# Message sums, norm and router products: separate passes made one unrolled stage

**Profiler page.** One profiled execution on the slowest core, in us unless ns is written; L12 is line 12 of the kernel. 1 busy time (PEld: TensorE's weight loads), 2 busy tenths in 40 slices (PEclk: granted clock), 3 DMA queues, 4 the chain that ended last, 5 costly groups with the idle time before them and its releaser, 6 DMA issues. The chain is left out here.

```text
span 4862.9 us, 87580 instructions
## 1 busy us (share of the span) xinstructions
PE 4101.7 (84%) x23459; PEld 3447.7 (71%) x23459; DVE 3064.7 (63%) x6591; ACT 1645.3 (34%) x3824; POOL 2078.6 (43%) x2100
## 2 busy tenths in 40 slices
PE   7499999999999972998996777777764799999994
PEld 3399999999999962997885766666663466666662
DVE  4588888888888875555334233333214676777778
ACT  2244444444444434553221000000002456666651
POOL 0144444444444411000001777777760455545562
PEclk9799999999999985998998566666655899999997
DMA  3256555555555520002444333333330222222225
GB/s 88 73 167 168 167 167 166 169 166 168 166 168 166 168 57 13 18 10 65 152 151 130 105 105 105 104 105 105 105 97 11 53 61 53 59 53 61 48 43 120
DMA packets 228580, 505.54 MB, mean 104 GB/s; under 512 B 54790, under 2 KB 96796, under 8 KB 222155
## 3 DMA queue, kind: packets, MB, share of 16 engines
q0 software_dynamic: 116736, 313.66, 23.2%
q1 hardware_dynamic: 93237, 156.24, 11.8%
q10 hardware_dynamic: 18432, 33.56, 2.5%
HBM read 432.27 MB, written 71.01 MB: 103 GB/s over the span
## 5 line engine op out<-in xcount | busy, mean ns | idle before, releaser
L584 POOL DMA_INDIRECT big<-table,e_idx x784 | 763.8, 974 | 973.6 <-DVE e_idx L673 440.5
L937 POOL DMA_INDIRECT big<-table,e_idx x784 | 745.1, 950 | 945.4 <-DVE e_idx L973 706.8
L955 PE MATMUL psum<-e_near_hot,big 128*128 128x64 f32 x3136 | 601.0, 372 | 277.2 <-issue 191.3
L2232 POOL DMA_INDIRECT g_S<-gsrc,g_idx x512 | 551.0, 1076 | 590.4 <-DVE g_idx L2240 445.5
L955 PEld LDWEIGHTS psum<-e_near_hot,big 128*128 128x128 f32 x3136 | 578.5, 283 | 310.3 <-issue 225.0
L651 ACT ACTIVATE e_hT_hi<-psum 128x256 fp32r<-128x256 f32 x784 | 302.0, 385 | 897.8 <-PE psum L603 897.7
L681 DVE TENSOR_TENSOR big<-psum,big 128x512 f32<-128x512 f32 x784 | 539.7, 688 | 40.6 <-PE psum L603 27.2
L2440 PE MATMUL psum<-big 128*125 128x500 f32 x1024 | 510.9, 603 | 31.4 <-DVE big L2286 30.5
L997 DVE TENSOR_TENSOR big<-big,psum 128x128 f32 x196 | 56.6, 289 | 661.9 <-PE psum L955 603.6
L615 PE MATMUL psum<-e_w_hi,e_hT_lo 128*128 128x256 f32 x1568 | 443.2, 283 | 0.0
L615 PE MATMUL psum<-e_w_lo,e_hT_hi 128*128 128x256 f32 x1568 | 441.4, 282 | 0.0
(11 more groups left out here) (364 smaller groups left out, 8597.0 us busy)
## 6 DMA issues: line engine op xcount, KB each, us to landing
big<-in_attr_t SPq DMA_DIRECT2D x392, 128.0 KB, 3.7
big<-gpart ACTq DMA_DIRECT2D x128, 256.0 KB
big<-table,e_idx POOLq DMA_INDIRECT x1568, 2.8
table<-C SPq DMA_DIRECT2D x26, 896.0 KB
table<-n_rows SPq DMA_DIRECT2D x24, 896.0 KB
experts<-big SPq DMA_DIRECT2D x15, 560.0 KB
big<-experts SPq DMA_DIRECT2D x3, 2800.0 KB
g_S<-gsrc,g_idx POOLq DMA_INDIRECT x512
```

The source lines that it names most:

```text
L584: pool.indirect_dma_start(G[:, j % 2, q, :], None, table, bass.IndirectOffsetOnAxis(idx[:, j, q:q + 1], 0)).then_inc(s[f"G_in{j % 2}{q}"], 16)
L937: pool.indirect_dma_start(G[:, j % n, q, :], None, c.table1, bass.IndirectOffsetOnAxis(idx[:, j, q:q + 1], 0)).then_inc(s[f"G_in{j % n}"], 16)
L955: last = pe.matmul(acc[:, b, :], G[:, j % n, q, b * 128:(b + 1) * 128], onehot[:, q, :], start=q == 0 and (b == 0 or s is sems[1]), stop=q ...
L2232: pool.indirect_dma_start(S[:, j, q, :], None, c.gsrc, bass.IndirectOffsetOnAxis(idx[:, j, 0, q:q + 1], 0)).then_inc(w_in[j], 16)
```

**Starting point.**

| what | before |
|---|---|
| median of 3 runs | 4858.88 us |
| the profiled execution | 4864.8 us, span 4862.9 us |
| TensorE (PE) busy in the span | 4101.7 us, 84% |
| VectorE (DVE) busy | 3064.7 us, 63% |
| ScalarE (ACT) busy | 1645.3 us, 34% |
| mean granted TensorE clock | 0.86 |

**Task.**

```python
xn = _layernorm(x)
# layer 0: agg = segment_sum(gate * core, dst); out = layernorm(agg + xn) * gamma + beta
x = x + gnn0(xn, ...) + mix0(xn, ...)          # mix0: xn @ mix + mix_c here
x = x + moe0(layernorm(x))                     # router: layernorm(x) @ router_w.T, 8 experts
xn = _layernorm(x)
x = x + gnn1(xn, ...) + mix1(xn, ...)          # segment_sum of relation messages
x = x + ffn1(layernorm(x))                     # router: layernorm(x) @ W_gat, 16 columns
```

**Change tried.**

`stage_sum` and the `stage_norm` that followed it become one stage, `stage_close`, in both layers. It is written out over all 25 tiles without loops. The fold is cut into five pieces; TensorE reads `c.agg` and `c.CT` directly; beta and the mixing block's constant come into the product as a row of ones times a constant row; statistics, square root, factors and the multiplications by gamma go by groups of five; TensorE's program alternates the sums of a later tile (ten ahead in the first layer, five in the second) with the turning of an earlier one and its router products. The normed rows go straight to `c.C`, the turned ones straight to `c.CT`, by ScalarE; VectorE copies the products out by groups. The semaphore release between the two stages is gone.

```diff
-def stage_sum(c, tag, first):
...
+class LayerStats:
...
+    def moments(self, dve, row, t):
+        dve.bn_stats(self.raw[:, t, :], row).then_inc(self.measured, 1)
+    def spread(self, dve, g):
+        rows = slice(g * GROUP, (g + 1) * GROUP)
+        even, odd, sq_even, sq_odd = (self.raw[:, rows, n] for n in (1, 4, 2, 5))
+        both, gap, var = (a[:, rows] for a in (self.both, self.gap, self.var))
+        dve.wait_ge(self.measured, (g + 1) * GROUP)
+        dve.tensor_tensor(both, even, odd, ALU.add)
+        dve.tensor_tensor(var, sq_even, sq_odd, ALU.add)
+        self.step(dve, dve.tensor_tensor(gap, even, odd, ALU.subtract))
+        self.step(dve, dve.tensor_tensor(gap, gap, gap, ALU.mult))
+        dve.scalar_tensor_tensor(out=var, in0=gap, scalar=D / 4.0, in1=var, op0=ALU.mult, op1=ALU.add).then_inc(
+            self.var_ready, 1)
+    def root(self, act, g, eps):
+        rows = slice(g * GROUP, (g + 1) * GROUP)
+        act.wait_ge(self.var_ready, g + 1)
+        act.activation(self.var[:, rows], self.var[:, rows], ACT.Sqrt, scale=1.0 / D, bias=eps).then_inc(self.std_ready, 1)
+    def factors(self, dve, g):
+        rows = slice(g * GROUP, (g + 1) * GROUP)
+        dve.wait_ge(self.std_ready, g + 1)
+        self.step(dve, dve.reciprocal(self.rstd[:, rows], self.var[:, rows]))
+        dve.scalar_tensor_tensor(out=self.shift[:, rows], in0=self.both[:, rows], scalar=-0.5, in1=self.rstd[:, rows],
+                                 op0=ALU.mult, op1=ALU.mult).then_inc(self.ready, 1)
+    def normalize(self, act, out, row, t):
+        if t % GROUP == 0:
+            act.wait_ge(self.ready, t // GROUP + 1)
+        return act.activation(out, row, ACT.Identity, scale=self.rstd[:, t:t + 1], bias=self.shift[:, t:t + 1])
+def stage_close(c, tag, first, w_in, n):
...
+        def sums(t):
+            return c.ps[t % SUMS]
+        def turned_bank(t):
+            return c.ps[4 + t % 2][:, 0:KB * TP]
+        def products(g):
+            return c.ps[6 + g % 2][0:TP, 0:GROUP * n].rearrange("p (u n) -> p u n", u=GROUP)
...
+            @block.vector
+            def _(dve):
+                def fold(g):
+                    cols = c.agg[:, :, g * GC:(g + 1) * GC]
+                    dve.tensor_tensor(cols, cols, c.agg[:, :, WRAP + g * GC:WRAP + (g + 1) * GC], ALU.add).then_inc(s["folded"], 1)
+                def add_sums(g):
+                    for t in tiles(g):
+                        dve.wait_ge(s["summed"], t + 1)
+                        if first:
+                            dve.tensor_tensor(c.C[:, t, :], c.C[:, t, :], sums(t)[0:TP, 0:D], ALU.add).then_inc(s["c_added"], 1)
+                            dve.tensor_tensor(c.X[:, t, :], c.X[:, t, :], sums(t)[0:TP, D:2 * D], ALU.add).then_inc(s["added"], 1)
+                            dve.wait_ge(s["c_added"], t + 1)
+                            inner.moments(dve, c.C[:, t, :], t)
+                        else:
+                            dve.tensor_tensor(c.X[:, t, :], c.X[:, t, :], sums(t)[0:TP, 0:D], ALU.add).then_inc(s["added"], 1)
+                            if t % GROUP:
+                                dve.wait_ge(s["added"], t + SUMS)
+                                outer.moments(dve, c.X[:, t - 1, :], t - 1)
+                    if not first:
+                        dve.wait_ge(s["added"], t + SUMS + 1)
+                        outer.moments(dve, c.X[:, t, :], t)
+                    (inner if first else outer).spread(dve, g)
+                def close(g):
+                    dve.wait_ge(s["scaled"], (g + 1) * GROUP)
+                    if g == 0:
+                        dve.wait_ge(s["loaded"], 16 * n_loads)
+                    dve.tensor_tensor(grouped(c.C, g), grouped(c.C, g), bc(gb[:, 0, :], 1, GROUP), ALU.mult).then_inc(s["centred"], 1)
+                    dve.wait_ge(s["centred"], g + 1)
+                    dve.tensor_tensor(grouped(c.X, g), grouped(c.X, g), grouped(c.C, g), ALU.add).then_inc(s["x_closed"], 1)
+                    dve.wait_ge(s["x_closed"], g + 1)
+                    for t in tiles(g):
+                        outer.moments(dve, c.X[:, t, :], t)
+                    outer.spread(dve, g)
+                def take(g):
+                    dve.wait_ge(s["prod"], (g + 1) * GROUP)
+                    dve.tensor_copy(c.gate[:, g * GROUP:(g + 1) * GROUP, 0:n], products(g)).then_inc(s["out"], 1)
+                dve.sem_inc(s["added"], SUMS)
+                dve.sem_inc(s["out"], 2)
+                fold(0)
+                if first:
+                    dve.memset(one_row[:, :], 0.0).then_inc(s["const_made"], 1)
+                    dve.memset(const[:, :], 0.0).then_inc(s["const_made"], 1)
+                    dve.wait_ge(s["loaded"], 16 * n_loads)
+                    dve.wait_ge(s["const_made"], 2)
+                    dve.memset(one_row[0:1, :], 1.0).then_inc(s["const_made"], 1)
+                    dve.tensor_tensor(const[0:1, :], gb[0:1, 1, :], c.mix_c[0:1, :], ALU.add).then_inc(s["const_made"], 1)
+                fold(1)
+                add_sums(0)
+                if first:
+                    fold(2)
+                    inner.factors(dve, 0)
+                    for g in range(NG):
+                        if g + 1 < NG:
+                            add_sums(g + 1)
+                        close(g)
+                        if g + 3 < NG:
+                            fold(g + 3)
+                        if g + 1 < NG:
+                            inner.factors(dve, g + 1)
+                        outer.factors(dve, g)
+                        if g:
+                            take(g - 1)
+                else:
+                    for g in range(NG):
+                        if g + 2 < NG:
+                            fold(g + 2)
+                        outer.factors(dve, g)
+                        if g + 1 < NG:
+                            add_sums(g + 1)
+                        if g:
+                            take(g - 1)
+                take(NG - 1)
...
             @block.scalar
             def _(act):
+                def scale_inner(g):
+                    for t in tiles(g):
+                        inner.normalize(act, c.C[:, t, :], c.C[:, t, :], t).then_inc(s["scaled"], 1)
+                def rows(g):
+                    for t in tiles(g):
+                        if first and t % GROUP == 0:
+                            act.wait_ge(s["x_closed"], g + 1)
+                        outer.normalize(act, c.C[:, t, :], c.X[:, t, :], t).then_inc(s["rows"], 1)
+                        if t:
+                            keep(t - 1)
+                def keep(t):
+                    act.wait_ge(s["turned"], t + 1)
+                    act.activation(c.CT[:, :, t * TP:(t + 1) * TP], turned_bank(t).rearrange("p (b n) -> p b n", b=KB),
+                                   ACT.Copy).then_inc(s["kept"], 1)
+                eps = c.eps[0:TP, :]
                 if first:
+                    inner.root(act, 0, eps)
+                    scale_inner(0)
+                    for g in range(NG):
+                        if g + 1 < NG:
+                            inner.root(act, g + 1, eps)
+                        outer.root(act, g, eps)
+                        if g + 1 < NG:
+                            scale_inner(g + 1)
+                        rows(g)
+                else:
+                    outer.root(act, 0, eps)
+                    for g in range(NG):
+                        rows(g)
+                        if g + 1 < NG:
+                            outer.root(act, g + 1, eps)
+                keep(NT - 1)
             @block.tensor
             def _(pe):
+                def front(t):
+                    pe.wait_ge(s["folded"], t // GROUP + 1)
+                    pe.wait_ge(s["added"], t + 1)
+                    for b in range(KB):
+                        last = pe.transpose(sums(t)[0:TP, b * 128:(b + 1) * 128], c.agg[:, b, t * TP:(t + 1) * TP], c.ident[:, :])
+                    if first:
+                        pe.wait_ge(s["const_made"], 4)
+                        pe.matmul(sums(t)[0:TP, D:2 * D], one_row[:, :], const[:, :], start=True, stop=False)
                         for b in range(KB):
+                            last = pe.matmul(sums(t)[0:TP, D:2 * D], c.CT[:, b, t * TP:(t + 1) * TP], c.mix[:, b, :],
+                                             start=False, stop=b == KB - 1)
+                    last.then_inc(s["summed"], 1)
+                def back(t):
+                    pe.wait_ge(s["rows"], t + 1)
+                    if t > 1:
+                        pe.wait_ge(s["kept"], t - 1)
+                    for b in range(KB):
+                        last = pe.transpose(turned_bank(t)[:, b * TP:(b + 1) * TP], c.C[:, t, b * 128:(b + 1) * 128],
+                                            c.ident[0:TP, 0:TP])
+                    last.then_inc(s["turned"], 1)
+                def product(t):
+                    pe.wait_ge(s["kept"], t + 1)
+                    if t == 0:
```

(73 more changed lines are left out.)

**Outcome.** Run time went down by 1.7%.

The kernel takes 4778.95 us, the median of 4 runs (4777.17 to 4783.40), against 4858.62 us before: a ratio of 0.9834, 95% interval 0.9817 to 0.9852, that is 79.7 us less. The prediction was 4811 us with a range of 4784 to 4838. The profiled execution has a span of 4777.7 us, TensorE busy 4098.6 us (86%), VectorE 3031.2 us (63%), ScalarE 1616.2 us (34%), mean granted clock 0.87.

What follows compares the result with a forecast made beforehand. No engine was taken as the limit: the stages ran as passes one after another, all on the path. Overlapping them was to save 30 us in the first layer and 18 in the second, together 48: 4811 us, range 4784 to 4838.

Steps and rivals of the forecast that it cites:

- the stages are on the path: Both layers' sum and norm stages: everything after waits for them, so all of the change lies on the path.
- letting the passes overlap: Both layers: stages ran as passes over all 25 tiles one after another; overlapping them, with copies and loops dropped, saves 48 us.
- First layer, 122 us: First layer, fold to route: 23 us a group and 7 to begin, 122 us against 151.7 before, 30 saved.
- 13 of waiting: First layer, each group: TensorE waits some 9 us for VectorE's chain, then 4 us for ScalarE's scalings and a first row.
- 1.3 us for the sums and 1.3 us for turn and products: First layer, per tile on TensorE before: sums at mostly 2.4 GHz, turn and products at 1.2 GHz; about 2 us at best after.
- Second layer, 84 us: Second layer, fold to last turned copy: about 2 us a tile, 10 to begin, plus group edges; 102 us before, 18 saved.
- 5 us at each group's edge: Second layer: 5 us added at each edge of a group of five tiles, beside about 2 us a tile on TensorE.
- the time could end on the other side: TensorE at 1.2 GHz, groups serial at 33 us: first layer 165 us, second 108, kernel about 4878; chance of slower 0.04.
- the old loop's hand-off: Norm's loop before: 2.47 us a tile through three engines, VectorE waiting 1.73 us of it on the turned tile.

**Why the prediction was right in its direction and too small in its size.**

The main cause of the 79.7 us is a hand-off in the norm's loop, which scales, turns and multiplies one tile of 125 rows after another. Before, ScalarE copied each tile's router products out between two scalings, so each tile was a full ring of ScalarE, TensorE and ScalarE: 2.49 us, of which TensorE worked about half. Moving that one copy to VectorE in the old kernel, and nothing else, gave 4810.95 us, 45.7 us less, 23 us in each layer. Putting the copy back into the new kernel took 20.4 us of the gain away (4797.41 us). It is less there because TensorE has another tile's sums to do inside the ring: the ring took 2.10 us a tile, where TensorE alone needs 1.68. So the copy's share is 20 to 46 of the 79.7 us, depending on what else has been changed. The Trainium skill ("Perfetto Trace Analysis", section Optimization Strategies) advises, when TensorE is idle waiting for others, to optimize the engines that block the critical path. The trace agrees: TensorE waited 1.15 us a tile for ScalarE. But ScalarE was idle itself, for 37.9 us of the second layer's loop, waiting for the products that it was to copy; what had to change was its order, not its speed.

What is left of the gain beside the 45.7, 34 us, comes with the rest of the merge. It can be read from the old kernel with the copy moved and the new one with its passes run one after another over all 25 tiles, which took 4765.60 us. In the second layer, folds, sums, statistics and factors take 41.8 us in the former (3627.05 to 3668.84) and 28.7 in the latter (3603.42 to 3632.09), where the row statistics are taken between the sums; turning and products take 37.8 us (to 3706.62) against 29.3 (to 3661.41). How much of the second difference is the loop's wrap, how much the copies to staging tiles, was not separated. In the first layer the same two kernels take 128.4 and 108.4 us; the add of beta to the whole array, 6.82 us of VectorE before, is part of TensorE's product there.

Point by point:

- That the stages are on the path and that all they lose shortens the kernel: right. The merged stages of the two layers gave 33.6 and 43.4 us, and the kernel 79.7.
- That the gain comes from letting the passes overlap: not borne out as the reason. The new stage with its passes one after another, the same operations in another order, took 4765.60 us and saved 91.0 us, 11 more than the interleaved one; of the overlap it keeps that of the sums with their statistics and of the scalings with the closings, within a pass. Interleaving by groups costs the first layer 9.6 us (118.1 against 108.4). TensorE's busy time is nearly the same in both orders (71.2 and 70.0 us), and so is its mean granted clock (0.70 and 0.69); the difference is in its standing still, 46.9 us against 38.5, as it waits 8.6 to 10.6 us at each of four groups for VectorE and ScalarE, where the other order has one wait of 33.2 us. The Trainium skill ("Perfetto Trace Analysis", section Matmul Optimizations) says that TensorE scales its power with its utilization and that matmuls should therefore run back to back in batches. The trace agrees for the sums, whose unbroken run was granted 0.91, but not for the turns and products: their unbroken run, 29.5 us of work, stayed at 0.50, so that the batches raised the stage's mean clock not at all. The second layer had 0.50 in either order (69.6 and 68.9 us).
- First layer, 122 us from five groups of 23 us and 7 to begin: the total came near, 118.1 us, but in part by luck. TensorE's first turn of each group, with the wait before it in brackets (timeline, kernel after):

```profile
1801.19 0.68 PE L1712 MATMUL psum<-ident,C 125*128 125x125 f32 x2 [10.64 <-ACT C L1530]
...
1824.54 0.68 PE L1712 MATMUL psum<-ident,C 125*128 125x125 f32 x2 [9.97 <-ACT C L1530]
...
1847.20 0.68 PE L1712 MATMUL psum<-ident,C 125*128 125x125 f32 x2 [8.60 <-ACT C L1530]
...
1868.81 0.68 PE L1712 MATMUL psum<-ident,C 125*128 125x125 f32 x2 [10.22 <-ACT C L1530]
...
1877.32 0.68 PE L1712 MATMUL psum<-ident,C 125*128 125x125 f32 x2 [2.57 <-ACT C L1530]
```

  By the sum the first group's turns begin after 20 us (7, and 13 of waiting), and a group takes 23. They began after 34.6 us (1766.57 to 1801.19), since TensorE first does ten tiles' sums; three groups then took 23.4, 22.7 and 21.6 us, and the last two, with no sums left to do, 8.5 and 7.3 us to the stage's end, where the sum has 23 and 10. The late beginning and the short end cancel. Inside a group, too, two errors cancel: the wait was 8.6 to 10.6 us, not 13, and a tile took 2.3 to 2.8 us, not 2. The prediction's own 1.3 us for the sums and 1.3 us for turn and products make 2.6 before the added product.
- Second layer, 84 us from fold to last copy by 2 us a tile, 5 us at each group's edge and 10 to begin (which add up to 85): this is the step that failed. It took 58.7 us (3616.33 to 3675.02). TensorE's first turn of each group, as above (timeline, kernel after):

```profile
3625.57 0.68 PE L1712 MATMUL psum<-ident,C 125*128 125x125 f32 x2 [4.74 <-ACT C L1530]
...
3635.95 0.68 PE L1712 MATMUL psum<-ident,C 125*128 125x125 f32 x2 [2.55 <-ACT C L1530]
...
3647.32 0.68 PE L1712 MATMUL psum<-ident,C 125*128 125x125 f32 x2 [2.70 <-ACT C L1530]
...
3657.64 0.68 PE L1712 MATMUL psum<-ident,C 125*128 125x125 f32 x2 [1.64 <-ACT C L1530]
...
3667.95 0.68 PE L1712 MATMUL psum<-ident,C 125*128 125x125 f32 x2 [2.24 <-ACT C L1530]
```

  The beginning took 9.2 us, near the 10. But a tile took 1.68 us, not 2, and a group 10.3 to 11.4 us, so that an edge cost 2 to 3 us, not 5; the last five tiles, with no sums beside them, took 1.15 us each. The 2 us has no working in the prediction. Added up, the records of a tile's turn, products and sums (0.63, 0.86 and 0.77 us) make 2.26, but they overlap and fit into 1.68. The edge is shorter because TensorE still has a turn, products and the next tile's sums to do (3631.52 to 3633.41) while VectorE takes the last statistics and makes the next factors (to 3635.27). This term alone is 25 us too long, and with the first layer's 4 us it accounts for 29 of the 32 us between 4811 and 4779.
- That the time could end on the other side, if TensorE stayed at 1.2 GHz and each group were serial: the first half came true in the second layer (0.50 throughout), without the harm, since a tile at that clock still took 0.8 us less than the old ring.

In all, the prediction named the old loop's hand-off (2.47 us a tile, VectorE waiting 1.73) but did not take it apart, so its removal had no term of its own in the sum. Who released ScalarE, TensorE's products 1.52 us after it had become free, prices it: about 1 us a tile (TensorE waited 1.15), 25 tiles, two layers, an estimate of some 50 us, where the copy moved alone measured 45.7.

**What to carry to other kernels.**

Where a loop's time per tile is near the sum of what several half-idle engines do, look for the ring: an engine that first produces work for another and then waits in its own order for the result of that work before it produces more. Moving the waiting operation to an engine outside the ring, here one line of the old kernel, can give more than half of what a rewrite gives. Before interleaving stages, try them unrolled one after another; an interleaving with one engine's pass in the middle of each group can be slower than the passes it merges, here by 9.6 us in the first layer.

**What was not expected of the hardware.**

The last stage, the same code in all runs, took 1083.1 to 1101.1 us in seven profiled executions, where a merged stage repeated to within 0.3 us; the cause was not tried. The savings of the two kernels with one layer merged add to 87.7 us where both layers together give 79.7, which the intervals of the three allow.

In the first layer with its passes one after another, TensorE was granted 0.91 in its run of sums, which have 256-column products in them, and 0.50 (1.2 GHz) in its run of turns and 8-column products, though it worked through 29.5 us of them without a wait.
